# A fused attention and mixture-of-experts block: the experts' second products in three rounded passes, their low parts on POOL, and a new order of the work

## The chip, the cores and the metric

One Trainium2 chip, all 8 cores, each with one sequence of the batch and no exchange between cores. The metric is the device time in microseconds of the slowest core. Before: 269.72 us, the median of three runs (269.43 to 270.14).

## The reference, cut to what matters

Per core, `x` has 1024 tokens of 256 channels in fp32. A layer norm and three levels of overlapping windowed attention (windows of 128, 256 and 512) are followed by a residual; then a second layer norm and the experts:

```python
shared = silu(X @ sW1 + sb1) @ sW2 + sb2
logits = einsum('btd,ed->bte', X, routing_W) + expert_bias
activation = sqrt(softplus(logits))
combine = one_hot(top-2 of activation) * its value
hdn = silu(einsum('nd,edh->enh', Xf, rW1) + rb1)          # 8 experts, h = 128
y = einsum('enh,ehd->end', hdn, rW2) + rb2                # second products, d = 256
out = x + shared + einsum('ne,end->nd', combine, y)
```

The kernel treats the shared expert as a ninth one with the weight 1, so there are 9 experts of one shape (E1 = 9).

## The kernel before, in words

All engines walk one list of steps, `ORDER`, that is written out by hand as words; each engine does its own share of each step, in that order, and waits on semaphores. `steps_of` turns words into steps. Attention words: K and Q (projections), G (row maxima), D (the stacking DMAs, issued by SP at L531), ST (scores, L1130, and their exponentials on ACT, L733), the colon and the semicolon (sums and weighted values, L1156 and L1163), I, N, H (the inverse sum, the normalising, the split in a high part on ACT, L741, and a low part on POOL, L628). Additions of exponentials in pairs are POOL's, L643.

Expert words, for each of four groups g of 256 tokens (two tiles of 128): a (layer norm statistics, with POOL's power, L656 and L658), n (normalising on VectorE, DVE, L934), t (transposes and split), l (router logits), e, q and p (softplus and top 2, on ACT and small DVE operations), c (weights, POOL, L662 to L670), d (their transpose), b (broadcast of two experts' weights into a PSUM bank, L1279, and a copy of the bank into `hs` by ACT, L773), w (first products of one expert, six rounded fp32r passes of 256 columns, L1035, then ACT's tanh, L784, and two DVE operations, L996 and L998, that leave the weighted hidden values in `hs[:, e, :]`), y (second products of one tile for three experts, L1295; after the last three a product with the biases, L1298, and DVE's addition to `x1`, L1003). So `y3.12` is group 3, tile 1, last third. Once a group's two tiles are done, SP stores both, L573.

Everything that TensorE, PE, writes from steps with a bank goes over a ring of six PSUM banks once the scores are done. A step's bank is given by the order alone: the one that was used up longest ago. PE waits (`free`) until the last reader of the step that had the bank before is done.

The second products take `hs` and `w2_sb` as they are, in fp32. The first products and the output projection run three rounded passes: high by high, low by high, high by low.

The steps `PX` and `PY` load `x` and `w2`; `PW1`, `PWO` and `PR` prepare weights. The functions that the change touches are printed here:

Of the kernel before, what the change touches and what calls it, by code (L numbers as in the profile page):

```python
# [126 lines left out]
PR K6 M5 Q6 ST ; G6.1 R5 : ; D5.3 ST ST G6.0 : ST I ST N K7 ST Q7 D6.0 D6.1 H D6.2 D6.3 V11.2 D7.0 ST D7.1 M6 ST Z0
G7.1 ST : R6 : ; ; I L0 D7.2 N H G7.0 ST ST V11.0 K8 M7 Q8 ST ST ST G8.3 ; R7 : D8.0 D7.3 ST Z1 G8.0 ST L1 D8.1 D8.2
ST V20.0 ST ST G8.1 D8.3 ; ST ST : ST G8.2 X0 I ST Y0 ST ST K9 M8 Q9 N D9.0 R8 D9.1 : : H G9.0 ; ; L2 ST ST ST ST I
G9.1 N ST ST V20.2 ST H ST G9.2 ; ST ST ; G9.3 Y1 P1 ST X1 ST K10 D9.2 D9.3 K11 ST M9 Q10 ST ; D10.0 : R9 G10.3 ST Y2  # L130
ST Q11 ST ST ST G10.0 ST ST D10.1 : I ; ST N ST ST G10.1 H ST ST ; ; D10.2 ST G10.2 ST ST : ; D10.3 M10 ST R10 G11.3
ST ST V21.2 ; G11.1 ST : I ST ST X2 X3 N V21.0 ST ST G11.0 H ST ; ST D11.0 ST G11.2 ST O0 ST ST D11.1 a0 O2 n0 D11.2
ST a1 M11 ST ; ST t0 R11 : ST n1 ST D11.3 l0 p0 ; e0 q0.0 ST ST q0.1 t1 ST ; ST q0.2 ST : I ST ST N l1 ST ST : ; : c0
H ; d0 e1 ST ST q1.0 b0.0 q1.1 w0.0 ST p1 q1.2 b0.1 ST w0.1 ST w0.2 b0.2 ST w0.3 ST : ; : ; I c1 N b0.3 H w0.4 w0.5
# [1217 lines left out]
```

## Time and profile before

| | before |
|---|---|
| median of three runs | 269.72 us |
| the profiled execution | 272.58 us |
| its span on the slowest core (core 2) | 270.8 us |
| spans of the eight cores | 262.4 to 270.8 us |
| PE busy (share of the span) | 249.7 us (92%) |
| DVE busy | 190.8 us (70%) |
| ACT busy | 126.2 us (47%) |
| POOL busy | 79.6 us (29%) |

The profile is of one execution. Busy time says which engine has most to do; the waits, the chain and the windows say what ends last in each stage. Matmul records overlap, since each is counted to its modelled end: the distance from start to start is what a matmul costs PE. An fp32 matmul leaves two records, an fp32r matmul one.

### The profile page before, as it was taken

How to read it: one execution, taken by the hardware profiler on the slowest of the kernel's cores; microseconds unless marked ns; L12 is line 12 of the kernel's file. 1: busy time of each engine (PE TensorE's matmuls, PEld its weight loads, DVE VectorE, ACT ScalarE, POOL GpSimd, SP SyncE). 2: the span in 40 equal slices, each digit the busy share in tenths (PEclk: the TensorE clock that was granted, in tenths of full speed). 3: DMA queues.
4: the chain of work that ended last, by engine and by line, in shares of the span. 5: the costliest groups of instructions: out<-in, count | busy, mean ns of one | idle time of the engine just before them, and what ended most of it. 6: DMA issues, size and time to landing. Idle time of an engine off the chain costs nothing.

```text
span 270.8 us, 5443 instructions; the slowest of 8 cores (262.4 to 270.8 us)
## 1 busy us (share of the span) xinstructions
PE 249.7 (92%) x1976; PEld 182.5 (67%) x1976; DVE 190.8 (70%) x439; ACT 126.2 (47%) x245; POOL 79.6 (29%) x95
## 2 busy tenths in 40 slices
PE   6399999999899998899998999898999999999995
PEld 2168898888585866664564245543468999999994
DVE  1317827677867895789696967889588789695471
ACT  1035265353453735464585554556573245353430
POOL 8340000300110110011827586955652113250000
PEclk9959999999999999999799999999999999999999
DMA  5980896636794886895906960000000001010101
GB/s 72 286 288 13 179 204 147 138 68 142 165 202 105 179 187 156 222 233 115 243 2 175 213 140 2 0 1 2 1 2 0 0 4 39 1 41 0 41 0 39
DMA packets 16650, 27.40 MB, mean 101 GB/s; under 512 B 3323, under 2 KB 7025, under 8 KB 16625
## 3 DMA queue, kind: packets, MB, share of 16 engines
q1 hardware_dynamic: 16097, 26.95, 41.9%
q8 instruction: 16, 0.26, 0.4%
q10 hardware_dynamic: 528, 0.11, 0.2%
q14 instruction: 9, 0.07, 0.1%
HBM read 7.79 MB, written 1.05 MB: 33 GB/s over the span
## 4 chain that ended last, share of the span: by engine, by line
PE 64%; DVE 13%; SPq 8%; DMA 6%; issue 4%; ACT 3%; ACTq 0%; DVEq 0%
PE gen L1035 19%; PE gen L1295 10%; SPq L531 8%; PE st L1130 6%; PE o L1163 6%; DVE mx L839 6%; DMA late<-winT 4%; PE gen L1097 4%; PE sum L1163 3%; PE st L1035 3%; PE gen L1228 3%; DMA stacked<-pack 2%; PE st L1295 1%; DVE pack L831 1%; ACT probs L733 1%
## 5 line engine op out<-in xcount | busy, mean ns | idle before, releaser
L839 DVE TENSOR_REDUCE mx<-gen 128x1 f32<-128x512 f32 (+3 forms) x110 | 67.4, 673 | 20.8 <-PE gen L1097 20.7
L733 ACT ACTIVATE probs<-st 128x512 f32<-128x512 f32 (+2 forms) x112 | 60.6, 579 | 40.7 <-PE st L1130 34.7
L1130 PE MATMUL st<-stacked 97*128 97x512 f32 (+3 forms) x184 | 46.3, 348 | 5.4 <-ACT probs L733 3.8
L1130 PEld LDWEIGHTS st<-stacked 97*128 97x128 f32 x184 | 27.5, 190 | 23.8 <-issue 10.3
L628 POOL TENSOR_TENSOR xt_lo<-o_n,xt_hi 128x512 fp32r<-128x512 f32 (+2 forms) x12 | 14.3, 1188 | 85.7 <-ACT xt_hi L741 85.7
L1295 PE MATMUL gen<-late 128*128 128x256 f32 x126 | 30.1, 380 | 0.0
L643 POOL TENSOR_TENSOR late<-probs 128x512 f32<-128x512 f32 x18 | 22.8, 1288 | 18.7 <-ACT probs L733 12.0
L1163 PE MATMUL o<-probs,v_sb 128*32 128x512 f32 (+4 forms) x368 | 28.0, 418 | 0.0
L1295 PEld LDWEIGHTS gen<-late 128*128 128x128 f32 x126 | 22.7, 190 | 2.4
L996 DVE SCALAR_TENSOR_TENSOR th<-th,late 128x256 f32<-128x256 f32 x36 | 15.9, 441 | 9.4 <-ACT th L784 9.3
L662 POOL TENSOR_TENSOR cw<-sp,half 128x16 f32<-128x16 f32 x4 | 12.0, 2996 | 23.1 <-DVE sp L987 23.1
L1035 PE MATMUL gen<-xt_hi,wl_hi 128*128 128x448 f32 (+3 forms) x46 | 17.5, 381 | 0.8 <-DVE xt_lo L821 0.4
L1097 PE MATMUL gen<-pack 32*128 32x256 f32 (+2 forms) x176 | 14.6, 374 | 3.6 <-ACT v_sb L706 1.1
L784 ACT ACTIVATE th<-gen,b1h 128x256 f32<-128x256 f32 x26 | 12.4, 483 | 9.7 <-PE gen L1035 8.8
L701 ACT ACTIVATE pack<-gen,bcol 128x512 fp32r<-128x512 f32 x16 | 11.0, 688 | 12.5 <-PE gen L1035 10.9
L831 DVE SCALAR_TENSOR_TENSOR pack<-gen,bcol,pack 128x512 fp32r<-128x512 f32 x16 | 11.7, 745 | 6.8 <-ACT pack L701 6.7
L1163 PEld LDWEIGHTS o<-probs,v_sb 128*32 128x32 f32 x368 | 10.1, 109 | 9.3 <-issue 4.7
L1097 PEld LDWEIGHTS gen<-pack 32*128 32x128 f32 x176 | 7.8, 183 | 12.6 <-issue 11.3
L1035 PE MATMUL gen<-xt_hi,wl_lo 128*128 128x448 f32 (+3 forms) x46 | 16.2, 352 | 0.0
L1035 PE MATMUL gen<-xt_lo,wl_hi 128*128 128x448 f32 (+3 forms) x46 | 16.2, 352 | 0.0
L1163 PE MATMUL sum<-probs,ones 128*32 128x128 f32 (+4 forms) x272 | 15.6, 355 | 0.0
L1228 PE MATMUL gen<-late 128*128 128x512 f32 (+1 forms) x24 | 11.3, 621 | 4.4 <-DMA late<-winT 4.4
(203 smaller groups left out, 519.2 us busy)
## 6 DMA issues: line engine op xcount, KB each, us to landing
stacked<-pack SPq DMA_DIRECT2D x120, 128.0 KB, 2.5
late<-winT SPq DMA_DIRECT2D x3, 768.0 KB, 11.2
stacked<-pack SPq DMA_DIRECT2D x24, 96.0 KB, 2.3
late<-w SPq DMA_DIRECT2D x6, 384.0 KB, 4.4
late<-x SPq DMA_DIRECT2D x2, 512.0 KB, 4.5
out<-late SPq DMA_DIRECT2D x4, 256.0 KB, 2.1
late<-woutT SPq DMA_DIRECT2D x3, 256.0 KB, 11.1
probs<-x SPq DMA_DIRECT2D x2, 256.0 KB, 6.2
```

Source lines behind the costliest of these rows:

```text
L531: sy.dma_start(stacked[32 * r:32 * r + 32, slot(h), :, g, 0:n].bitcast(F32), pack[32 * g:32 * g + 32, h % 2, kp:qp + 1:qp - kp, 0:n].bitca ...
L643: gp.tensor_tensor(acc_of(op)[:, 0:qv], one, two, ALU.add).then_inc(ad_done, 1)
L733: ac.activation(queries(probs[:, (k - 1) % 2, g * BANK:(g + 1) * BANK]), queries(st[:, g % 2 * BANK:(g % 2 + 1) * BANK]), ACT.Exp, scale=S ...
L831: ve.scalar_tensor_tensor(per_window(pk[:, lo, 0:n], l, u), windows(bk[:, :], l, u), bias, per_window(pk[:, hi, 0:n], l, u).bitcast(F32), ...
L839: ve.tensor_reduce(mx[:, slot(number(l, u, hg)), t0:t0 + n], bk[:, 0:n * lev.width].rearrange("p (t k) -> p t k", k=lev.width), AX_X, ALU. ...
L996: ve.scalar_tensor_tensor(tanh, tanh, 1.0, hs[:, e, :], ALU.add, ALU.mult).then_inc(t1_done, 1)
L1035: last = te.matmul(dst, a(k), c(k), start=(n == 0), stop=(n == 3 * KD - 1))
L1097: last = te.matmul(bank_of((*op[:5], g))[:, t * lev.width:(t + 1) * lev.width], pack[rows, h % 2, Q_HI, j * P:(j + 1) * P], pack[rows, h % ...
L1130: last = te.matmul(st[:, c:c + qv], stacked[0:97, slot(h), 0, g, c0 + kt * P:c0 + (kt + 1) * P], stacked[0:97, slot(h), 1, g, c0:c0 + qv], ...
L1163: last = te.matmul(dst[32 * g:32 * g + 32, col:col + qv], v_sb[:, u, j, 32 * h:32 * h + 32] if kind == "PV" else ones[:, :], probs[:, (k - ...
L1228: last = te.matmul(bk[:, 0:cn], wout_st[l - 1][:, k, m * P:(m + 1) * P], win_st[l][:, k, c0:c0 + cn], start=(k == 0), stop=(k == KD - 1))
L1295: te.matmul(bk[:, 0:D], hs[:, e, t * P:(t + 1) * P], w2_sb[:, e, :], start=(e == 0), stop=False)
```

## The change

1. **Second products.** Each fp32 matmul of L1295 becomes three fp32r matmuls: high by high, high by low, low by high.
2. **`w2` in two parts.** A new step `P2` (`PW2`): ACT rounds all of `w2` (128x2304) into a stacking slot that is done with, DVE subtracts for the low part.
3. **`hs` in two parts.** New steps h (`HS`), three for a group, of three experts each (128x768): ACT rounds, POOL subtracts; the very last subtraction (group 3, last third) is DVE's. The parts lie in spent attention buffers, one set for all groups, so the rounding waits until the second products of the group before are done, and DVE's write into `hs` waits for POOL's subtraction of that third of the group before.
4. **The weights' copy is gone.** ACT no longer copies the bank of step b to `hs`; DVE's first operation (L996) reads the bank itself. The bank is held until its second expert's L996 and L998 are done.
5. **Stores by tile.** SP stores each tile as it is done: eight DMAs of 128 KB in place of four of 256 KB.
6. **Order.** The whole of `ORDER` is written anew, in the attention levels too.

```diff
-                if op[0] == "CB":
-                    e0 = 2 * op[2]
-                    ne = min(2, E1 - e0)
-                    act.wait_ge(f_ready, f_no[op])
-                    ac.activation(hs[:, e0:e0 + ne, :],
-                                  bank_of(op)[:, 0:ne * GN].rearrange("p (e n) -> p e n", n=GN),
-                                  ACT.Copy).then_inc(f_act, 1)
+                if op[0] == "PW2":
+                    act.wait_ge(w2_in, 16 * 3)
+                    act.wait_ge(st_ready, last_st(9))
+                    ac.activation(w2_hi, w2_sb, ACT.Copy).then_inc(w2_rounded, 1)
+                if op[0] == "HS":
+                    p = op[2]
+                    act.wait_ge(f_dve, f_dve_no[("W1", g, 3 * p + 2)])
+                    if g:
+                        act.wait_ge(f_ready, f_no[("W2", g - 1, GT - 1)])
+                        act.wait_ge(hl_done, W2_PARTS * (g - 1) + p + 1)
...
+                    ac.activation(hs_part(p, 0), hs[:, 3 * p:3 * p + 3, :], ACT.Copy).then_inc(hh_done, 1)
...
+                if op[0] == "HS" and op != LAST_HS:
+                    p = op[2]
+                    pool.wait_ge(hh_done, W2_PARTS * g + p + 1)
+                    gp.tensor_tensor(hs_part(p, 1), hs[:, 3 * p:3 * p + 3, :], hs_part(p, 0).bitcast(F32),
+                                     ALU.subtract).then_inc(hl_done, 1)
...
+                if op == LAST_HS:
+                    p = op[2]
+                    dve.wait_ge(hh_done, W2_PARTS * g + p + 1)
+                    ve.tensor_tensor(hs_part(p, 1), hs[:, 3 * p:3 * p + 3, :], hs_part(p, 0).bitcast(F32),
+                                     ALU.subtract).then_inc(last_lo, 1)
+                if op[0] == "PW2":
+                    dve.wait_ge(w2_rounded, 1)
+                    dve.wait_ge(st_ready, last_st(10))
+                    ve.tensor_tensor(w2_lo, w2_sb, w2_hi.bitcast(F32), ALU.subtract).then_inc(w2_split, 1)
...
-                    dve.wait_ge(f_act, f_act_no[("CB", g, e // 2)])
-                    ve.scalar_tensor_tensor(tanh, tanh, 1.0, hs[:, e, :], ALU.add, ALU.mult).then_inc(t1_done, 1)
+                    cb = ("CB", g, e // 2)
+                    dve.wait_ge(f_ready, f_no[cb])
+                    ve.scalar_tensor_tensor(tanh, tanh, 1.0, bank_of(cb)[:, e % 2 * GN:(e % 2 + 1) * GN],
+                                            ALU.add, ALU.mult).then_inc(t1_done, 1)
...
-                    pe.wait_ge(f_dve, f_dve_no[("W1", g, (part + 1) * E1 // W2_PARTS - 1)])
-                    for e in range(part * E1 // W2_PARTS, (part + 1) * E1 // W2_PARTS):
-                        te.matmul(bk[:, 0:D], hs[:, e, t * P:(t + 1) * P], w2_sb[:, e, :],
-                                  start=(e == 0), stop=False)
+                    if ("HS", g, part) == LAST_HS:
+                        pe.wait_ge(last_lo, 1)
+                    else:
+                        pe.wait_ge(hl_done, W2_PARTS * g + part + 1)
+                    rows = slice(t * P, (t + 1) * P)
+                    for j in range(3):
+                        e = 3 * part + j
+                        for n, (lo, w) in enumerate(((0, w2_hi), (0, w2_lo), (1, w2_hi))):
+                            te.matmul(bk[:, 0:D], hs_part(part, lo)[:, j, rows], w[:, e, :],
+                                      start=(e == 0 and n == 0), stop=False)
```

The new order from the end of the scores on (the last ST stands in its first line):

```
... ST ST : q1.2 ; : I ; N c1 b0.1 w0.2 w0.3 H b0.2 b0.3 w0.4 h0.0 w0.5
w0.6 w0.7 O4 b0.4 y0.00 d1 h0.1 a2 w0.8 n2 h0.2 O6 b1.0 y0.10 w1.0 w1.1 t2 a3 y0.01 b1.1 y0.02 l2 p2 w1.2 b1.2 w1.3 e2
q2.0 w1.4 y0.11 y0.12 h1.0 w1.5 q2.1 b1.3 q2.2 w1.6 b1.4 h1.1 n3 y1.10 w1.7 w1.8 t3 c2 y1.11 y1.00 l3 d2 h1.2 y1.01
b2.0 e3 q3.0 q3.1 q3.2 p3 y1.02 y1.12 w2.0 w2.1 b2.1 b2.2 w2.2 c3 w2.3 w2.4 h2.0 w2.5 b2.3 d3 w2.6 w2.7 b2.4 w2.8
y2.10 y2.00 h2.1 h2.2 b3.0 w3.0 w3.1 y2.01 b3.1 b3.2 y2.11 w3.2 y2.02 w3.3 w3.4 y2.12 h3.0 w3.5 b3.3 w3.6 b3.4 h3.1
w3.7 w3.8 y3.00 h3.2 y3.10 y3.11 y3.01 y3.02 y3.12
```

## Rows read from the trace of the kernel before

**Rows 1.** The cores: span, mean granted TensorE clock.
```profile
core 1: 262.4 us, clock 1.000
core 2: 270.8 us, clock 0.981
```
**Rows 2.** Windows: start:end, length, busy of PE, PEld, DVE, ACT, POOL, clock, DMA.
```profile
20.00:180.00 160.00, 149.88 (x1363) 104.50 (x1361) 122.16 (x222) 83.91 (x155) 43.04 (x38) 0.99 0.60 137
180.00:204.00 24.00, 23.05 (x169) 11.68 (x162) 18.68 (x66) 14.22 (x32) 14.55 (x16) 1.00 0.01 2
215.00:230.00 15.00, 15.00 (x107) 14.18 (x107) 13.08 (x50) 7.40 (x17) 3.04 (x3) 1.00 0.06 19
230.00:250.00 20.00, 20.00 (x136) 18.79 (x135) 14.01 (x50) 8.52 (x19) 5.57 (x10) 1.00 0.04 14
```
**Rows 3.** Windows of L1295 alone: length, busy of PE and PEld, clock, DMA.
```profile
215.00:230.00 15.00, 7.21 (x30) 5.41 (x30) 1.00 0.06 19
```
**Rows 4.** The chain of work that ended last, 205 to 218 us: start, us.
```profile
206.27 1.29 PE gen L1295 x6
207.57 2.18 PE st L1035 x18
...
214.64 0.23 PE st L1279 x2
```
**Rows 5.** Timeline, where a tile's last product hands over: start, us, engine.
```profile
219.91 0.47 PE L1298 MATMUL gen<-b_st,ct 128*128 128x256 f32 x1
...
220.21 0.28 PE L1262 MATMUL gen<-wr_both,x_hi 128*128 128x16 f32 x2
...
220.46 0.41 DVE L1003 TENSOR_TENSOR late<-gen,late 128x256 f32<-128x256 f32 x1
```
**Rows 6.** Groups by shape, ACT: busy, mean ns, idle before.
```profile
L773 ACT ACTIVATE late<-gen 128x512 f32<-128x512 f32 x8 | 4.7, 605 | 4.6 <-PE gen L1279 4.6
...
L753 ACT ACTIVATE w_hi<-late 128x2304 fp32r<-128x2304 f32 x1 | 2.1, 2130 | 0.0
```
**Rows 7.** Groups by shape, POOL.
```profile
L662 POOL TENSOR_TENSOR cw<-sp,half 128x16 f32<-128x16 f32 x4 | 12.0, 2996 | 23.1 <-DVE sp L987 23.1
L628 POOL TENSOR_TENSOR xt_lo<-o_n,xt_hi 128x512 fp32r<-128x512 f32 x8 | 10.2, 1279 | 54.4 <-ACT xt_hi L741 54.4
...
L628 POOL TENSOR_TENSOR xt_lo<-o_n,xt_hi 128x320 fp32r<-128x320 f32 x2 | 1.7, 868 | 23.2 <-ACT xt_hi L741 23.2
```
**Rows 8.** Groups by shape, DVE.
```profile
L998 DVE SCALAR_TENSOR_TENSOR late<-gen,small_w,th 128x256 f32<-128x256 f32 x26 | 12.6, 484 | 0.9
...
L908 DVE TENSOR_TENSOR w_lo<-late,w_hi 128x2304 fp32r<-128x2304 f32 x1 | 2.5, 2547 | 0.0
```
**Rows 9.** Timeline, two experts' DVE operations back to back.
```profile
258.04 0.42 DVE L996 SCALAR_TENSOR_TENSOR th<-th,late 128x256 f32<-128x256 f32 x1
...
258.49 0.48 DVE L998 SCALAR_TENSOR_TENSOR late<-gen,small_w,th 128x256 f32<-128x256 f32 x1
258.89 0.42 DVE L996 SCALAR_TENSOR_TENSOR th<-th,late 128x256 f32<-128x256 f32 x1
```
**Rows 10.** Windows of L996 alone: length, DVE busy and count, clock, DMA.
```profile
215.00:230.00 15.00, 3.36 (x8) 1.00 0.06 19
```
**Rows 11.** Timeline, DVE beside POOL, at 181 and 206 us.
```profile
180.71 3.84 POOL L643 TENSOR_TENSOR late<-probs 128x512 f32<-128x512 f32 x3
180.83 2.59 DVE L934 TENSOR_SCALAR xn<-late,mv,rs 128x256 f32<-128x256 f32 x2
...
206.06 1.27 POOL L628 TENSOR_TENSOR xt_lo<-o_n,xt_hi 128x512 fp32r<-128x512 f32 x1 [2.50 <-ACT xt_hi L741]
206.37 1.23 DVE L996 SCALAR_TENSOR_TENSOR th<-th,late 128x256 f32<-128x256 f32 x1 [1.06 <-ACT th L784]
```
**Rows 12.** The end: the chain's last piece, and the stores' issue to landing.
```profile
267.76 0.43 DVE late L1003
...
out<-late SPq DMA_DIRECT2D x4, 256.0 KB, 2.1
```

More of the change, by code:

```diff
@@ L146, in steps_of @@
     group = lambda h: (h // 4, h // 2 % 2, h % 2)
-    fills = {"PR": ("PR",), "P1": ("PW1",), "PO": ("PWO",)}
+    fills = {"PR": ("PR",), "P1": ("PW1",), "PO": ("PWO",), "P2": ("PW2",)}
     loads = dict(L="PL", Z="PX", Y="PY")
     sums = [b for b in bursts if summed_at(levels, b)]
-    small = dict(a="F1", n="FN", t="T2", l="LG", p="TP", e="EX", q="LP", c="CW", d="CT", b="CB", w="W1")
+    small = dict(a="F1", n="FN", t="T2", l="LG", p="TP", e="EX", q="LP", c="CW", d="CT", b="CB", w="W1", h="HS")
     groups = list(dict.fromkeys(b[:3] for b in bursts))
@@ L277, in block_kernel @@
     f_no = numbered(f_signals)
-    f_act_no = numbered([op for op in f_items if op[0] == "CB"])
     f_dve_no = numbered([op for op in f_items if op[0] != "CB"])
+    last_of = lambda cb: ("W1", cb[1], min(2 * cb[2] + 1, E1 - 1))
     pc_no = numbered([op for op in f_items if op[0] == "PC"])
@@ L287, in block_kernel @@
     last_at = {item_of(op): at for at, (is_fill, op) in enumerate(steps)}
+    for op in f_items:
+        if op[0] == "CB":
+            last_at[op] = max(last_at[op], last_at[last_of(op)])
     for at, (is_fill, op) in enumerate(steps):
@@ L397, in block_kernel, with hs_part @@
         b2_hi = late[0:C3, 7936:7936 + D]
+        S = [stacked[:, n, :, :, :].rearrange("p a b c -> p (a b c)") for n in range(2)]
+        w2_hi, w2_lo = (S[n][:, 0:E1 * D].rearrange("p (e d) -> p e d", e=E1) for n in range(2))
+        tail = pack[:, 0, :, :].rearrange("p a b -> p (a b)")
+        HP = 3 * GN
+        LAST_HS = ("HS", G - 1, W2_PARTS - 1)
+        def hs_part(p, lo):
+            a = S[lo][:, E1 * D + p * HP:E1 * D + (p + 1) * HP] if p < 2 else tail[:, lo * HP:(lo + 1) * HP]
+            return a.rearrange("p (e n) -> p e n", e=3)
         def bank(name):
@@ L569, in expert_op @@
                     sy.dma_start(w2_sb[:, part, :], w2[:, part, :]).then_inc(w2_in, 16)
-                if op[0] == "W2" and op[2:] == (GT - 1, W2_PARTS - 1):
-                    g = op[1]
+                if op[0] == "W2" and op[3] == W2_PARTS - 1:
+                    t = op[1] * GT + op[2]
                     sy.wait_ge(f_dve, f_dve_no[op[:3]])
-                    sy.dma_start(out.rearrange("(t p) d -> p t d", p=P)[:, g * GT:(g + 1) * GT, :],
-                                 x1[:, g * GT:(g + 1) * GT, :]).then_inc(out_done, 16)
+                    sy.dma_start(out.rearrange("(t p) d -> p t d", p=P)[:, t, :], x1[:, t, :]).then_inc(out_done, 16)
             walk(attn_op, expert_op)
-            sy.wait_ge(out_done, 16 * G)
+            sy.wait_ge(out_done, 16 * TT)
         @block.gpsimd
@@ L768, in expert_op @@
                     ac.activation(sp[:, 1, :, :], sp[:, 0, :, :], ACT.Exp, scale=-1.0).then_inc(e_done, 1)
-                if op[0] == "CB":
-                    e0 = 2 * op[2]
-                    ne = min(2, E1 - e0)
-                    act.wait_ge(f_ready, f_no[op])
-                    ac.activation(hs[:, e0:e0 + ne, :],
-                                  bank_of(op)[:, 0:ne * GN].rearrange("p (e n) -> p e n", n=GN),
-                                  ACT.Copy).then_inc(f_act, 1)
+                if op[0] == "PW2":
[8 more added lines that the diff above has]
+                        act.wait_ge(hl_done, W2_PARTS * (g - 1) + p + 1)
+                    elif p < 2:
+                        act.wait_ge(st_ready, last_st(10))
+                    else:
+                        act.wait_ge(a_dve, a_dve_no[("MT", 2, 1, 0)])
+                        for n in range(4):
+                            act.wait_ge(stack_in[slot(10)][n], STACK * (earlier(10) + 1))
+                    ac.activation(hs_part(p, 0), hs[:, 3 * p:3 * p + 3, :], ACT.Copy).then_inc(hh_done, 1)
                 if op[0] == "W1":
```

43 lines of the change are left out of this document (21 added, 22 removed).

## Prediction, made blind

> **What bounds the kernel now.** I read the cores first: the slowest has 270.8 us, the fastest 262.4 [rows 1]; the first lost clock and time early and the stages after 204 us are alike, so I work on core 2's trace and take differences, not levels. Then the windows. In 20 to 180 us PE is busy for 149.9 of 160 us, in 180 to 204 us for 23.05 of 24; in 215 to 250 us it is busy for every microsecond [rows 2]. The chain of work that ended last is PE's own instructions, one after the other, through the experts' stage [rows 4]. What follows PE's last product is short: an addition of 0.43 us and a store of 2.1 us [rows 12]. So from about 204 us on the kernel ends when PE has issued its work, and any microsecond taken from PE there is a microsecond of the kernel, as long as the other engines keep up. DVE is the next: 13.08 of 15 us in 215 to 230, 14.01 of 20 in 230 to 250 [rows 2].
>
> **The passes.** A third of a tile, three experts in fp32, leaves six records and costs PE 1.29 us; 18 rounded matmuls of the same 256 columns cost 2.18 us, that is 0.121 each, or 0.115 each without the wait at the first [rows 4]. Nine take 9 x 0.115 = 1.03 us. Each third saves 0.26 us; there are 24 thirds (4 groups, 2 tiles, 3 parts), so PE saves **6.2 us**. With 0.121 it would be 4.9 us; I take 0.115, since the weights and shapes are those of L1035 and nothing stands between. All of it lies after 204 us but a few thirds, and on the path. The broadcast b (0.23 us for two matmuls [rows 4]), w and the transposes are unchanged on PE.
>
> **ACT.** Removed: 20 copies of the banks, 16 of 0.605 us [rows 6] and 4 of half the size. Added: 12 roundings of 128x768. From 0.605 us at 512 and 2.13 us at 2304 columns the slope is 0.85 ns a column, so 0.82 us each. 9.8 us in place of about 11; ACT has 7.4 of 15 us to do there [rows 2], so in sum nothing. But a rounding is long, and the tanh of the next experts is queued behind it, 0.8 us at a time.
>
> **POOL.** Eleven subtractions of 128x768. From 0.868 us at 320 and 1.279 us at 512 columns [rows 7] the slope is 2.14 ns a column: 1.83 us each, 20 us in all, on an engine with 3.04 of 15 and 5.57 of 20 us [rows 2]. In sum it is hidden. In POOL's own queue they stand behind and ahead of c, whose power takes 3.0 us [rows 7], and of the norms' power (a). The chain is what counts: from the last hidden value of a third to its second product there is now a rounding (0.82), a subtraction (1.83) and two or three hand-overs.
>
> **Where that chain is not covered.** Signals first: the last product of a tile starts at 219.91, the next PE instruction at 220.21, DVE's answer at 220.46 [rows 5]; a reader starts 0.25 us after PE's next instruction. I take 0.1 us for each other hand-over, so rounding and subtraction are ready for PE about 0.25 + 0.82 + 0.1 + 1.83 + 0.1 = 3.1 us after PE went on. Then I walk along the new order. Since there is one set of parts, h1.0 can begin only when y0.12 is done, and the first user, y1.10, stands behind w1.5, b1.3, w1.6 and b1.4. With 0.69 us for a w (six matmuls) and 0.115 for each matmul of a b this cover is 0.69 + 0.23 + 0.69 + 0.12 = 1.73 us: PE waits **about 1.4 us**. After y1.12 a whole group of w stands ahead of y2.10, and POOL is ready. After y2.12 the cover ahead of y3.00 is 0.69 + 0.23 + 0.69 + 0.12 + 1.38 = 3.1 us, even with the chain: nothing, or some 0.2 us. At the end, w3.8's tanh, two DVE operations, the rounding and DVE's own subtraction (128x768; 0.9 us, scaled from 2.547 us at 2304 [rows 8]) take about 0.5 + 0.9 + 0.8 + 0.9 and signals, with DVE and ACT a little behind: some 4.3 us against four thirds of 1.03: 0.2 us.
>
> **DVE.** L996 now reads PSUM, like L998 at 0.484 us [rows 8]. Its pair runs in 0.85 us from start to start, 0.45 and 0.40 [rows 9]; I add 0.07 us for each of 36. Nothing or 0.1 are the bounds. In 215 to 230 us there are eight of them [rows 10] and five thirds (30 of L1295's records [rows 3], six for each): DVE goes from 13.08 to 13.6 us and PE from 15.0 to 13.7. There DVE is as long as PE, and whatever comes in lumps (the norm, the router's small operations, the top 2) delays a w, which holds a bank. The banks are tighter too: that of a b is held until both its experts are through. By walking the order I find three such places: t3 behind n3 and the router of group 2, about 0.5 us; y1.02, whose subtraction stands in POOL behind the last one and c2, 0.3 us; b2.4 and w2.8, behind nine experts in a row at 0.92 us on DVE against 0.81 on PE, 0.3 us. Together **1.1 us**. Where c stands ahead of h on POOL it costs no more than that, as a group's w lie between.
>
> **Beside POOL.** While POOL added at 180.71 to 184.55, two DVE operations took 2.59 us together; L996, 0.42 us elsewhere [rows 9], started at 206.37, ended just after L628 and took 1.23 us [rows 11]. Both worked from SBUF alone. L998, with an operand in PSUM, shows nothing of it: single ones are at 0.48 us and so is the mean of 26 [rows 8, 9]. So the move of L996 to the bank takes away 36 meetings with POOL's subtractions; what is left to meet are the norm's scaling, the router's chain and the top 2, at most some 1 us each. The Trainium skill ("SBUF — State Buffer", the section "SBUF: two separate sides") calls the pair of ports that DVE and POOL share an exclusive lock, held for a whole instruction; by that rule each of the eleven long subtractions could hold up DVE for 1.8 us. The trace agrees for additions and stretches. In this order most of them lie beside w steps, so I take 0.3 us of PE time, with 0 and 3 as bounds.
>
> **Other parts.** P2 costs ACT 2.1 us and DVE 2.5 us [rows 6, 8] among the last scores. ACT has 14.2 and DVE 18.7 of 24 us there [rows 2]; behind it in ACT's queue are exponentials, but PE has the logits, two score steps and three sum or value steps (4 us) before it needs them. I take 0.2 us; with that cover gone, 2. The last store is half as large: a gain of 0.1 us at most, the other store before it costs SP an issue that nobody waits for. The attention levels are reordered too. They hold 10.1 + 0.95 us of PE's idle time after 20 us [rows 2]; I see no pattern in the new order that takes or adds much, two w fewer stand among the last scores, and price it at 0, between -2 and +2 us. The two dropped waits on ACT cost nothing.
>
> **The sum.** -6.2 + 1.4 + 0.4 (y3.00 and the end) + 1.1 + 0.3 + 0.2 - 0.1 = -2.9; DVE's banks will not all meet in the worst way, as I laid each lump end to end, so I take -3.3 us. On the profiled execution that is 272.6 to 269.3. It ran 2.9 us above the median of the runs, and I subtract from the median: 269.7 - 3.3 = **266.4 us**.
>
> **Rivals.**
> - *All of it arrives*: the waits vanish in the slack of a few tenths everywhere; 269.7 - 6.2 = 263.5 us. For it: PE has not one wait after 204 us now. Against it: the cover at y1.10 is 1.4 us short by rows.
> - *The lock or DVE's queue eats most*: each of four meetings (n3, the router's chain of two groups, the top 2) delays DVE by about 1 us where it is as long as PE, half of which PE feels: 2.0 us more, 268.4 us. For it: the meetings at 181 and 206 us [rows 11]. By the lock rule of the Trainium skill this is how it would come out. Against: the order keeps q3 and p3 ahead of the next h.
> - *Slower: the strips serialise.* One set of parts and POOL in the chain: if a subtraction had to wait as L996 did beside L628, 0.8 us [rows 9, 11], at some eight thirds with no cover left, it would be 6.4 us more: 266.4 + 6.4 = 272.8 us. It decides from 0.5 us of added wait for each of the 12 strips on. The attention part losing 3 us or more gives the same sign. Against: the eight subtractions of 512 columns have a mean of 1.28 us, as long as the one at 206 us [rows 7, 11].
> - *The passes do not get cheaper*: would need 0.14 us for a rounded matmul; L1035 speaks against it [rows 4].
>
> **Chances.** Forecast, 264.6 to 268.2: 0.48. All of it, below 264.6: 0.17. Most eaten, 268.2 to 268.9: 0.12. Within 0.8 us of now (0.3%, about what a measurement of this kernel can tell from no change): 0.11. Slower: 0.12. That makes faster 0.77, same 0.11, slower 0.12. The range for 8 in 10 leaves out the far end of "all of it" and the worst of "slower": 263.2 to 270.6 us.
>
> **What would show it.** L1295 with 216 records for 24 thirds, 0.115 us apart; POOL's subtractions at 1.83 us; one PE wait of over 1 us on POOL ahead of the first third of group 1; short PE waits on DVE about group 2; L996 near 0.48 us and never above 0.6. The prediction is wrong if PE's idle time before 204 us moves by more than 2 us, if POOL's operations stretch, or if PE shows no wait after 204 us.

## The result, and the profile after

The changed kernel took **276.21 us** (median of 5 runs), the kernel before in the same session 270.14: a ratio of 1.015, 95% interval 1.009 to 1.022. It is slower; the forecast of 266.4 us and the range of 263.2 to 270.6 us both miss it. (Every ratio here leaves out the executions in which one die of the chip ran at a lower clock, two of the five for the changed kernel, while the medians in microseconds count all of them, so where the two disagree the ratio is the one to go by.)

The cores of the profiled execution, beside [rows 1]:

```profile
core 0: 269.9 us, clock 0.987
...
core 6: 267.2 us, clock 0.987
core 7: 274.0 us, clock 0.969
```

The stretches of [rows 2], on core 7 (columns as there):

```profile
20.00:180.00 160.00, 149.69 (x1362) 102.75 (x1361) 123.55 (x217) 84.70 (x156) 46.92 (x42) 1.00 0.61 137
180.00:204.00 24.00, 23.56 (x133) 11.48 (x136) 17.36 (x61) 13.59 (x27) 7.16 (x9) 0.79 0.01 1
215.00:230.00 15.00, 14.26 (x122) 14.05 (x121) 12.41 (x44) 6.37 (x14) 5.22 (x6) 1.00 0.06 19
230.00:250.00 20.00, 17.52 (x145) 17.04 (x146) 17.12 (x57) 7.91 (x16) 13.22 (x14) 1.00 0.04 14
```

PE is as busy in 180 to 204 us as it was, at a granted clock of 0.79 where it had 1.00, and it idles in the experts' stage, where it had not one gap. The groups that answer to [rows 6 to 8]: the rounding on ACT, the subtraction on POOL (eight of the eleven; the three that write `pack` have 1.84 us), the first of two DVE operations with its operand now in PSUM, and the smaller store.

```profile
L673 POOL TENSOR_TENSOR stacked<-late,stacked 128x768 fp32r<-128x768 f32 x8 | 14.8, 1848 | 16.6 <-ACT stacked L806 16.6
L1037 DVE SCALAR_TENSOR_TENSOR th<-th,gen 128x256 f32<-128x256 f32 x28 | 11.6, 413 | 3.9 <-ACT th L815 3.8
L806 ACT ACTIVATE stacked<-late 128x768 fp32r<-128x768 f32 x8 | 6.7, 842 | 2.9 <-issue 1.8 <-PE gen L1346 0.8
...
out<-late SPq DMA_DIRECT2D x8, 128.0 KB, 1.7
```

The waits of PE on core 7 (who waited for whom: total, times, longest). The third, fourth and last rows are new; the first two belong to the program's start (the first is 0.7 us on core 6).

```profile
PE gen L1270 <- DMA late<-winT: 4.7, 1, 4.7
PE st L1057 <- POOL ident L609: 2.6, 1, 2.6
PE gen L1295 <- DVE xn L974: 2.2, 1, 2.2
PE st L1295 <- DVE xn L974: 1.9, 1, 1.9
...
PE gen L1343 <- POOL stacked L673: 1.2, 1, 1.2
```

**Where the time went.** I cut every core's trace at three landmarks that both kernels have: M0 and M11, the first and the last row maximum handed over, and PV, the last value product; then comes the stage up to the last bias product of the experts. From the timelines (us; the range is over cores):

```
                          to M0        M0-M11        M11-PV       clock there    stage     rest
before, 8 cores        23.7-29.5    147.2-150.0       23.5           1.00      64.2-64.3    3.5
after, cores 0 and 6   27.3, 28.4   151.7, 148.0   22.3, 22.3        1.00        65.6       2.9
after, other six       26.4-30.8    147.8-150.5     23.8-27.0     0.81-0.93    65.3-66.9    2.9
after, core 7             30.8         147.9          27.0           0.81        65.4       2.9
```

The start varies by 4 to 6.5 us between the cores of one execution (M0 at 23.6 to 31.3 us over the whole study), so I compare from M0 on. Core 6, the one core of after whose clock is 1.00 from M0 to the end, takes 267.2 - 28.4 = 238.8 us; before, the seven such cores took 238.5 to 239.9, median 239.0. **Where no clock is lost the change gives 0.2 us, where 3.3 were forecast** (one core against seven, and the seven spread over 1.4 us). The slowest core, 7, takes 274.0 - 30.8 = 243.2, 4.4 us more than core 6, all of it from M11 to PV: six of eight cores lose 1.5 to 4.7 us there against core 6, and the slowest core is the time. Core 7 is the slowest by its late start as well; cores 2 and 4 take longer from M0 on, 244.3 and 244.2 us, since their clock was low for 3.4 us in the attention levels too (from 84.5 and from 44.0 us; single cores of before and of e12 have such falls as well). Over all eight cores the median from M0 to the end is 242.8 us, and was 239.1: 3.7 us more, near the 4.1 us that the ratio gives.

The new order has moved two w and two broadcasts b from ahead of PV to behind it, 2 x 0.69 + 2 x 0.23 = 1.84 us of PE's work. Like for like, the stage had 64.2 + 1.8 = 66.0 us before and has 65.6: 0.4 gained. From M0 to PV, PE was idle for 9.2 to 10.7 us before on the seven cores (median 9.8) and is for 10.5 on core 6: under 1 us lost, by the median. The times say the same: the seven took 170.7 to 172.2 us there (median 171.3), core 6 takes 170.4 with 1.84 us less work. What follows the last product is 0.6 us shorter.

**The attention part.** The timeline of core 7 just ahead of t0, the first group's transposes (start, us, engine; in brackets the engine's idle time before it and what ended it):

```profile
175.99 2.74 DVE L974 TENSOR_SCALAR xn<-late,mv,rs 128x256 f32<-128x256 f32 x2 [1.21 <-issue]
176.04 3.82 POOL L659 TENSOR_TENSOR late<-probs 128x512 f32<-128x512 f32 x3
...
176.37 0.28 PE L1150 MATMUL gen<-ident,mx 128*16 128x128 f32 x1
178.65 0.27 DVE L878 TENSOR_SCALAR nm<-gen 16x128 fp32r<-16x128 f32 x1
...
178.88 0.63 PE L1295 MATMUL gen<-ident,xn 128*128 128x128 f32 x4 [2.23 <-DVE xn L974]
```

The scaling n0 (L974; 0.73 us elsewhere) starts beside three additions on POOL and takes 2.74 us; t0 stands right behind it, and PE idles 2.23 us. All eight cores have this same wait. Then the clock (windows of 1 us, columns as in [rows 2]; the granted clock is the last number but two):

```profile
177.00:178.00 1.00, 0.00 (x0) 0.00 (x0) 1.00 (x2) 0.42 (x1) 1.00 (x2) 1.00 0.00 0
178.00:179.00 1.00, 0.12 (x1) 0.16 (x2) 0.92 (x2) 0.00 (x0) 1.00 (x2) 1.00 0.00 0
179.00:180.00 1.00, 1.00 (x10) 1.00 (x10) 0.00 (x0) 0.46 (x1) 0.86 (x1) 1.00 0.00 0
180.00:181.00 1.00, 1.00 (x7) 1.00 (x7) 0.69 (x1) 0.14 (x1) 0.00 (x0) 0.53 0.04 8
181.00:182.00 1.00, 1.00 (x6) 0.90 (x5) 0.47 (x1) 0.04 (x1) 0.00 (x0) 0.50 0.00 0
```

It stays at 0.50 (the lower of its two levels, 1.2 GHz) to 187 us and falls once more from 193 to 197; matmuls of 256 columns are then 0.21 us apart instead of 0.115. On cores 1, 3, 4, 5 and 7 a fall of 3.4 to 10.2 us starts within 1.2 us of t0; on core 2 the first starts 12 us behind it, and cores 0 and 6 have none. In the kernel before such a meeting existed as well (the second row of [rows 11], and 2.58 or 2.59 us on every core), but it was n1's, and PE had score and value steps to do meanwhile.

**The experts' stage**, on core 6, which lost no clock there. The timeline at group 1's first third:

```profile
221.75 1.82 POOL L673 TENSOR_TENSOR stacked<-late,stacked 128x768 fp32r<-128x768 f32 x1 [5.13 <-ACT stacked L806]
...
222.93 3.33 DVE L1022 SCALAR_TENSOR_TENSOR sp<-sp 128x16 f32<-128x16 f32 x6
223.05 0.84 ACT L806 ACTIVATE stacked<-late 128x768 fp32r<-128x768 f32 x1
...
223.72 1.30 PE L1343 MATMUL gen<-stacked 128*128 128x256 f32 x9 [1.22 <-POOL stacked L673]
223.97 1.84 POOL L673 TENSOR_TENSOR stacked<-late,stacked 128x768 fp32r<-128x768 f32 x1 [0.39 <-ACT stacked L806]
...
227.44 0.73 DVE L974 TENSOR_SCALAR xn<-late,mv,rs 128x256 f32<-128x256 f32 x2
...
228.32 0.63 PE L1295 MATMUL st<-ident,xn 128*128 128x128 f32 x4 [1.93 <-DVE xn L974]
```

Two losses, both near POOL. y1.10 waits 1.22 us for its subtraction. And the router's six tiny operations (L1022), 1.23 us elsewhere (the next group's row below), take 3.33 us while POOL subtracts; n3 (L974) is queued behind them, and t3 on PE waits 1.93 us. On core 2 the clock falls right behind that wait, from 231.3 to 234.7 us, which is why its stage takes 66.9 us.

```profile
233.97 1.23 DVE L1022 SCALAR_TENSOR_TENSOR sp<-sp 128x16 f32<-128x16 f32 x6
```

### The profile page after: what moved, and what is told of

The parts are those of the page before. It is cut to its first block and busy times, and to the rows that moved or that the text cites. A ratio compares the mean times of both kernels' runs of the same rounds, so it can differ in the third digit from the quotient of the medians.

```text
span 274.0 us, 5622 instructions; the slowest of 8 cores (267.2 to 274.0 us)
## 1 busy us (share of the span) xinstructions
PE 250.0 (91%) x2048; PEld 182.0 (66%) x2048; DVE 197.5 (72%) x441; ACT 128.7 (47%) x238; POOL 99.3 (36%) x106
## 5 line engine op out<-in xcount | busy, mean ns | idle before, releaser
L870 DVE TENSOR_REDUCE mx<-gen 128x1 f32<-128x512 f32 (+3 forms) x108 | 66.1, 673 | 17.6 <-PE gen L1141 16.6
L1172 PE MATMUL st<-stacked 97*128 97x512 f32 (+3 forms) x184 | 47.9, 354 | 1.6 <-ACT probs L754 1.3
L1172 PEld LDWEIGHTS st<-stacked 97*128 97x128 f32 x184 | 27.7, 190 | 26.5 <-ACT probs L754 12.8
L1205 PE MATMUL o<-probs,v_sb 128*32 128x512 f32 (+4 forms) x368 | 30.0, 439 | 0.3 <-ACT probs L754 0.3
L673 POOL TENSOR_TENSOR stacked<-late,stacked 128x768 fp32r<-128x768 f32 x8 | 14.8, 1848 | 16.6 <-ACT stacked L806 16.6
L815 ACT ACTIVATE th<-gen,b1h 128x256 f32<-128x256 f32 x23 | 10.7, 475 | 16.0 <-PE gen L1079 15.8
L1270 PE MATMUL gen<-late 128*128 128x512 f32 (+1 forms) x28 | 13.6, 623 | 4.8 <-DMA late<-winT 4.7
L1205 PE MATMUL sum<-probs,ones 128*32 128x128 f32 (+4 forms) x272 | 16.7, 369 | 0.0
L683 POOL TENSOR_TENSOR cw<-sp,half 128x16 f32<-128x16 f32 x4 | 11.6, 2907 | 12.4 <-DVE sp L1027 12.4
L1079 PE MATMUL gen<-wl_hi,xt_hi 128*128 128x256 f32 x46 | 13.8, 300 | 0.9 <-DVE mx L870 0.7
L727 ACT ACTIVATE v_sb<-gen 128x512 f32<-128x512 f32 (+1 forms) x12 | 7.0, 580 | 16.1 <-PE gen L1079 16.1
```

Of the source, the lines that this page charges most:

```text
L673: gp.tensor_tensor(hs_part(p, 1), hs[:, 3 * p:3 * p + 3, :], hs_part(p, 0).bitcast(F32), ALU.subtract).then_inc(hl_done, 1)
L815: ac.activation(th[:, (g * E1 + e) % TH, :], bank_of(op)[:, 0:GN], ACT.Tanh, bias=b1h[:, e:e + 1], scale=0.5).then_inc(th_done, 1)
L870: ve.tensor_reduce(mx[:, slot(number(l, u, hg)), t0:t0 + n], bk[:, 0:n * lev.width].rearrange("p (t k) -> p t k", k=lev.width), AX_X, ALU. ...
L1079: last = te.matmul(dst, a(k), c(k), start=(n == 0), stop=(n == 3 * KD - 1))
L1172: last = te.matmul(st[:, c:c + qv], stacked[0:97, slot(h), 0, g, c0 + kt * P:c0 + (kt + 1) * P], stacked[0:97, slot(h), 1, g, c0:c0 + qv], ...
L1205: last = te.matmul(dst[32 * g:32 * g + 32, col:col + qv], v_sb[:, u, j, 32 * h:32 * h + 32] if kind == "PV" else ones[:, :], probs[:, (k - ...
```

## The experiments

Ratios are to the kernel before in the same session; the two numbers in "M11-PV" and "stage" (PV to the last bias product) are read as above.

**e1: which half of the change costs.** The changed code, with the order of before up to the last score step, P2 behind l1, and the changed tail.

```diff
-ST n0 M11 t0 R11 O2 ST a1 l0 ; p0 ST e0 n1 D11.3 q0.0 : q0.1 ...
+ST ST D11.1 a0 O2 n0 D11.2 ST a1 M11 ST ; ST t0 R11 : ST n1 ST D11.3 l0 p0 ; ... l1 P2 ST ST : ; : c0 H ; d0 e1 ...
```

> The changed kernel with the order of before up to the last score step (P2 put behind l1), and the new order from there on. Theory A, the loss lies in the new order of the attention levels (median core: the twelfth row-maximum hand-over 2.7 us later, the end of the scores 3.9 us later in spite of 1.8 us less work ahead of it): 269 to 271 us, the clock of the late scores at 1.0 on nearly all cores as in before. Rival B, the new operations themselves (P2, the experts' stage) cost it: 274 to 276 us as the changed kernel. Experts' stage, from the last value product to the last bias product, 65 us under both.

Measured: 276.40 us, ratio 1.013 [1.007, 1.020]. The clock is 1.00 on all eight cores from M11 to PV, so the falls in that stretch come with the new order, but it takes 26.5 us everywhere, 3.0 more than in the same order before. The stage, with 1.8 us less work in it, takes 64.5 us on four cores and 66.0 or 66.1 on the other four, where the clock falls right behind t3's wait of 1.9 us (core 5: from 231.1 to 234.5 us). The time was missed; PE has waits from M11 to PV that I had not counted (core 4):

```profile
PE gen L1321 <- DVE late L1042: 1.2, 1, 1.2
PE gen L1314 <- POOL cst L691: 0.8, 1, 0.8
PE st L1172 <- ACT probs L754: 0.6, 1, 0.6
PE gen L1079 <- DVE late L1042: 0.5, 1, 0.5
```

The first and the last are the banks: b's is now held until both its experts are through DVE (L1042).

**e2: the new order alone.** The code of before, in the new order up to the last score step, its own tail.

> The kernel of before, fp32 second products, with the new order up to the last score step (without P2) and its own from there on. Theory A: 273 to 275 us, and the granted clock below 1.0 in the late scores on several cores. Rival B: 269 to 271 us, clock as before.

Measured: 277.86 us, 1.023 [1.017, 1.029], above both ranges. Clock falls to 0.83 to 0.94 on six cores, 27.5 to 30.7 us from M11 to PV. The stage is that of before, 64.2. So the order makes the falls, without any pass, rounding or subtraction. Not all of the time is the clock's: the two cores without a fall take 26.1 us from M11 to PV and 173.9 and 174.2 us from M0 to PV, 2.6 us and more above the median of before, and where the two orders were joined PE has a wait of its own (core 2):

```profile
PE st L1279 <- ACT probs L733: 1.2, 1, 1.2
```

**e8: n0 and t0 moved together.** The code and order of before; n0 and M11 are moved to stand right ahead of t0, as in the new order, and a1 right behind it.

```diff
-O0 ST ST D11.1 a0 O2 n0 D11.2 ST a1 M11 ST ; ST t0 R11 : ST n1
+O0 ST ST D11.1 a0 O2 D11.2 ST ST ; ST n0 M11 t0 a1 R11 : ST n1
```

> The kernel of before, with only n0 moved later, to right ahead of M11, and t0 and a1 right behind it, so that the norm's scaling meets POOL's additions of the last score burst and PE has nothing between. Theory E: PE idles for 2 us at t0, the granted clock falls on several cores afterwards, and the kernel is 3 to 5 us slower than before. Rival F: slower by the wait alone, 2 us or less, with the clock at 1.0.

Measured: 275.77 us, from a single execution and so without an interval. On all eight cores M11 to PV takes 28.9 to 29.5 us at a mean clock of 0.88, against 23.5 at 1.00, and from M0 to the end the cores take 244.2 to 247.9 us. Here n0 itself is free (0.73 us) and it is n1 that meets POOL and keeps t1 waiting:

```profile
180.19 1.26 POOL L643 TENSOR_TENSOR late<-probs 128x512 f32<-128x512 f32 x1
180.31 2.56 DVE L934 TENSOR_SCALAR xn<-late,mv,rs 128x256 f32<-128x256 f32 x2 [2.47 <-issue]
...
183.01 1.09 PE L1253 MATMUL gen<-ident,xn 128*128 128x128 f32 x4 [3.28 <-DVE xn L934]
184.28 0.77 PE L1130 MATMUL st<-stacked 97*128 97x512 f32 x1 [0.18 <-ACT probs L733]
```

Four records of t1 take 1.09 us in place of 0.63: the clock is down right after the wait of 3.3 us. A few words of the order cost 5.4 to 6.0 us in that stretch.

**e5: t0 later.** R11 and O2 stand between n0 and t0.

```diff
-ST n0 M11 t0 R11 O2 ST a1 l0 ; p0
+ST n0 M11 R11 O2 ST t0 a1 ; l0 p0
```

> The changed kernel with t0 moved three steps back, behind O2 and the next score step (and l0 behind the next value step). Theory E: in the changed kernel n0's scaling meets POOL's three additions (2.7 us in place of 0.7), PE has nothing but t0 to do and stands idle for 2.2 us, and the granted clock then falls to half for some 5 to 10 us on six of eight cores. Here PE has 1.8 us of other work: its wait at t0 falls below 0.6 us, the clock of the late scores is 1.0 on nearly all cores, that stage (twelfth row-maximum hand-over to the last value product) is 22 us or less on all of them, and the slowest core gains 3 to 4 us: 271 to 272 us. Rival F, the clock falls there for the load as such, not for the idle stretch: the clock still falls on several cores and the time is within 1 us of the changed kernel's.

Measured: 272.21 us, 1.004 [0.999, 1.009]. Five cores 22.9 to 23.0 us, but two 24.5 and 24.6 and one 27.3 (clock 0.75): the wait is broken up into four of 0.4 to 1.0 us, and on four cores (one of the five, core 7, among them) the clock still falls, on core 4 from 180.6 to 194.2 us. So a wait of 2.2 us is not needed for a fall.

**e6: PE kept busy.** Five fp32 matmuls, whose result nobody reads, ahead of t0.

```diff
-ST n0 M11 t0 R11
+ST n0 M11 W5 t0 R11
```

> The changed kernel with five matmuls of 256 fp32 columns put ahead of t0, whose result nobody reads: DVE's and POOL's meeting is as before, PE works instead of standing idle. Theory E: stage of 22.3 to 22.8 us on all cores, clock 1.0, 271 to 272 us, as if the wait cost nothing but its own length. Rival F: clock falls as in the changed kernel, 274 to 276 us.

Measured: 273.44 us, 1.003 [1.000, 1.007]. M11 to PV is 22.6 or 22.7 us with a clock of 1.00 on **all eight cores**, with t0 as late as it was. The wait as such cost little (239.0 to 240.1 us from M0 to the end on cores 1 and 4 to 7; core 0 lost clock behind t3's wait, cores 2 and 3 from 14 to 173 us); it was the clock behind it that cost. The gap on core 1, filled:

```profile
174.98 2.43 PE L1221 MATMUL st<-ident 128*128 128x256 f32 x10 [0.34 <-ACT probs L754]
177.24 0.60 PE L1295 MATMUL gen<-ident,xn 128*128 128x128 f32 x4
```

The kernels of this study can be counted. The changed one, e2, and e3, e4, e9, e10 and e11 (below) have the gap of 2.2 us unfilled: on 44 of their 56 cores a fall starts within 1.2 us of t0. In before, e1, e6, e12 and e13 nothing like that gap stands there, and none of 40 cores has a fall within 5 us of t0.

**e4: short subtractions.** POOL subtracts 8 of 256 columns, and the third pass reads the rounded part in place of the low one, so the low part of the hidden values is left out of all but the last third.

```diff
-                    gp.tensor_tensor(hs_part(p, 1), hs[:, 3 * p:3 * p + 3, :], hs_part(p, 0).bitcast(F32),
-                                     ALU.subtract).then_inc(hl_done, 1)
+                    gp.tensor_tensor(hs_part(p, 1)[:, :, 0:8], hs[:, 3 * p:3 * p + 3, 0:8],
+                                     hs_part(p, 0)[:, :, 0:8].bitcast(F32), ALU.subtract).then_inc(hl_done, 1)
```

> The changed kernel with POOL's eleven subtractions cut to 8 of each 256 columns, and the third pass run on the high part again, so PE's work and the order are kept; the low part of the hidden values is left out of the result but for the last third. Theory C: both of PE's long waits (1.2 us at y1.10, 1.9 us at t3) shrink to less than 0.5 us each, and the kernel gains 2.5 to 3 us; what is left against before is in the attention levels. Rival D: under 1 us of gain, since DVE and the banks set the pace.

Measured: 273.66 us, 1.004 [0.999, 1.009]; stage 63.1 to 63.5, **2.3 us less**. The wait at y1.10 is gone and t3's is 1.3 us, not below 0.5 as I expected. The router's six operations are back at their usual length, 2.1 us less (core 3), and PE, which no longer waits at y1.10, comes to t3 earlier:

```profile
225.57 1.22 DVE L1022 SCALAR_TENSOR_TENSOR sp<-sp 128x16 f32<-128x16 f32 x6
```

**e9: short DVE.** The first of the two DVE operations on 8 of 256 columns, which leaves the weights out of most of the result.

```diff
-                    ve.scalar_tensor_tensor(tanh, tanh, 1.0, bank_of(cb)[:, e % 2 * GN:(e % 2 + 1) * GN],
+                    ve.scalar_tensor_tensor(tanh[:, 0:8], tanh[:, 0:8], 1.0, bank_of(cb)[:, e % 2 * GN:e % 2 * GN + 8],
```

> The changed kernel with the first of DVE's two operations of each expert (L1037) cut to 8 of 256 columns, so that the weights are left out of most of the result; order, PE's work and POOL's subtractions as they are. Theory D, DVE is as long as PE in the middle groups (2.8 to 2.9 of 3 us busy about 224 to 230 us): with some 9 us less work for it, the wait at t3 goes and the experts' stage falls from 65.6 to 62.5 us or less, the wait at y1.10 (1.2 us, on POOL) staying. Theory C, the ports alone: the router's chain is still held up by POOL and t3 still waits over 1.4 us; the stage stays above 64 us. The late scores' clock as in the changed kernel, so the whole gains no more than the stage.

Measured: 273.13 us, 1.011 [1.007, 1.015]; stage 65.3 to 65.5, as good as nothing. While the subtractions are long, DVE's length isn't what holds PE: the waits on POOL and behind n3 stay.

```profile
PE st L1295 <- DVE xn L974: 1.6, 1, 1.6
PE gen L1343 <- POOL stacked L673: 1.2, 1, 1.2
PE st L1295 <- DVE late L907: 0.8, 1, 0.8
```

**e10: both of them** (the edits of e4 and e9).

> Both cuts together, POOL's subtractions to 8 of 256 columns and DVE's first operation to 8: the low part of the hidden values and most of the weights are left out of the result. PE then has nobody to wait for after the scores: the stage shows PE's own work, by either theory 60.5 to 61.5 us, against 66.0 for the same work with fp32 products (64.2 us in the kernel before and 1.8 us of w and b that now lie behind the last value product).

Measured once, 272.05 us: stage 61.9 us on all cores, with one wait of 0.8 us (t3). Beside e4 the shorter DVE operations now bring 1.3 us. So PE's own work is some 61.1 us, against 66.0 with fp32 products.

**e11: fp32 products** in the changed kernel; roundings and subtractions still run, nobody reads the low parts.

```diff
-                        for n, (lo, w) in enumerate(((0, w2_hi), (0, w2_lo), (1, w2_hi))):
-                            te.matmul(bk[:, 0:D], hs_part(part, lo)[:, j, rows], w[:, e, :],
-                                      start=(e == 0 and n == 0), stop=False)
+                        te.matmul(bk[:, 0:D], hs_part(part, 0).bitcast(F32)[:, j, rows], w2_sb[:, e, :],
+                                  start=(e == 0), stop=False)
```

> The changed kernel with all its new operations, waits and its order, but each second product again one fp32 matmul, of the rounded high part of the hidden values and the fp32 w2, so their low part is left out of the result. It shows what the three passes alone bring where they stand. PE has 24 x 0.22 = 5.3 us more work. If PE set the end everywhere the stage would be 65.6 + 5.3 = 70.9 us; since PE now waits over 3 us for POOL and DVE, theories C and D both give 67.5 to 69.5 us. Rival: 71 us.

Measured: 280.98 us, 1.035 [1.028, 1.042]; stage 70.1 to 70.5, some 4.7 us more than after's 65.6 and above the 67.5 to 69.5 expected, and the waits of 1.7 (t3) and 1.2 us (POOL) stay. That is nearer to the number of the rival: the passes' gain arrives nearly whole, and the waits are a cost on top of it and not a bound that swallows it.

**e3 and e7: moving the router's chain and n3.** e3 puts the router's small operations ahead of the first subtraction of group 1; e7, beside e5's edit, puts n3 behind p2.

```diff
-q2.0 w1.4 y0.11 y0.12 h1.0 w1.5 q2.1 b1.3 q2.2 w1.6
+q2.0 q2.1 q2.2 w1.4 y0.11 y0.12 h1.0 w1.5 b1.3 w1.6
```

> The changed kernel with q2.1 and q2.2 moved to right behind q2.0, ahead of h1.0. Theory C, the router's chain of six small DVE operations is held up by POOL's two subtractions (3.33 us in place of 1.2) and t3 waits for it: that chain takes 1.2 us, PE's wait of 1.9 us at t3 falls below 0.5 us, and the kernel gains 1.5 us. Rival D, DVE is simply full there: the wait stays above 1.4 us and the time is the same within 0.5 us.

> e5 with n3 moved ahead to p2, so that the norm's scaling of group 3 is done before POOL's subtractions of group 1 begin, and y1.01 ahead of d2. Theory C in a narrower form: t3's wait of 1.9 us on DVE's scaling comes from the router's chain being held up by the subtractions and the scaling queued behind it; with the scaling out of that queue the wait goes, and the experts' stage falls from 65.6 to about 64 us. Rival D, DVE is full: a wait of the same length turns up at another bank, 65.3 us or more.

Measured: e3 275.89 us, 1.017 [1.011, 1.022], stage 66.5 to 66.8; e7 272.88 us, 1.006 [1.002, 1.009], stage 65.4 to 65.5. In both t3's wait on xn shrinks or goes and others appear, in e3 `PE gen L1321 <- DVE late L1042` of 2.1 us, in e7 two of 1.2 and 0.6 us on DVE. In e3 the six operations do get out of POOL's way (1.23 us), but the next DVE operations then meet the two subtractions (core 1):

```profile
221.84 1.81 POOL L673 TENSOR_TENSOR stacked<-late,stacked 128x768 fp32r<-128x768 f32 x1 [5.14 <-ACT stacked L806]
221.87 1.81 DVE L1027 SCALAR_TENSOR_TENSOR sp<-lgp,sp 128x16 f32<-128x16 f32 x1
...
226.47 2.23 DVE L974 TENSOR_SCALAR xn<-late,mv,rs 128x256 f32<-128x256 f32 x2
```

L1027 takes 0.18 us elsewhere, L974 0.73. On six cores of e3 the clock falls behind the wait of 2.1 us besides (core 0: from 225.4 to 228.8 us), and there PE's idle time in the stage is 2.3 us, less than after's 3.2, though the stage is longer. In e7 the six operations still take 3.33 us, and the bank that PE waits for is freed by a DVE operation behind them. So what is moved out of a meeting with POOL leaves the next operation of the queue in it.

**e12: the two stores alone**, in the kernel before.

```diff
-                if op[0] == "W2" and op[2:] == (GT - 1, W2_PARTS - 1):
+                if op[0] == "W2" and op[3] == W2_PARTS - 1:
```

> The kernel of before with the one part of the change that costs nothing, a store for each tile. From the last bias product to the end it takes 2.9 us, as in the changed kernel, in place of 3.5: 0.6 us or 0.2% faster. Rival: the stores are bounded by their fixed cost and the whole is the same within 0.1 us.

Measured: 270.23 us, 1.001 [0.998, 1.004]. What follows the last bias product is 3.0 or 3.1 us in place of 3.5.

**e13: a version from what was learned.** e6, and the two thirds of group 1 whose subtractions meet the router's chain as plain fp32 products.

```diff
+        FP32 = (("HS", 1, 0), ("HS", 1, 1))
...
+                    elif ("HS", g, part) in FP32:
+                        pe.wait_ge(f_dve, f_dve_no[("W1", g, 3 * part + 2)])
...
+                        if ("HS", g, part) in FP32:
+                            te.matmul(bk[:, 0:D], hs[:, e, rows], w2_sb[:, e, :], start=(e == 0), stop=False)
+                            continue
```

> The changed kernel with PE kept busy ahead of t0 (as in e6_pe_kept_busy), and the first two thirds of group 1 as plain fp32 products, whose rounding and subtraction are left at 8 of 256 columns (nobody reads them); the result is the whole one. Theory C (the two waits of the experts' stage come from the two long subtractions at 221 to 226 us): both go, 1.2 and about 1.5 of 2 us, and four thirds cost 0.22 more each, 0.9: PV to the last bias product 63.5 to 64.2, and 90.3 us behind the last row maximum in place of 91.2 before; time 1 to 2 us under the kernel before in cores that lose no clock earlier, ratio about 0.995. Rival (DVE's own queue sets t3): only the 1.2 goes, 65.3.

Measured: **269.85 us, 0.996 [0.993, 0.999]**, the only kernel of the study that beats the one before (270.54 us there), by 0.4%. The stage takes 63.6 to 63.9 us, within 63.5 to 64.2 as the theory of the two subtractions said, and four thirds in it are dearer. On five cores M11 to PV is 22.7 us; on three it is 24.4 with a clock of 0.93, from a fall that starts 12 us behind t0. All that PE still waits for from 172 us on, on core 3:

```profile
PE st L1298 <- DVE xn L977: 0.9, 1, 0.9
PE st L1224 <- ACT probs L756: 0.3, 1, 0.3
PE st L1175 <- ACT probs L756: 0.3, 1, 0.3
```

**e14 and e15: the passes in the old order of the scores**, with the fp32 thirds of e13, P2 behind w0.3 (e14) or behind q1.2 (e15).

> The scores' order of the kernel before, P2 not behind l1 but behind the last w ahead of the value products, with the two fp32 thirds of e13. No wait that costs clock is in that order, so all cores at 1.00 from the last row maximum on. If P2's 3.0 us of e1_old_scores came from its place among the scores: 23.5 to 24 from there to PV, and 63 to 64 for the rest of PE's work, 0.996 of the time before. If PV's normalisation waits for its 2.5 us on DVE: 25 to 26 and a ratio of 1.003.

> As e14, with P2 behind q1.2, between the last score steps. Nearer to the exponentials that PE waits for, so 24 to 25.5 us to PV if P2's place among ACT's exponentials is what cost; as e14 else.

Measured: e14 274.56 us, 1.011 [1.006, 1.016], M11 to PV 26.6 or 26.7 us on six cores; e15 275.36 us, 1.018 [1.013, 1.022], 29.3 to 30.1 us, with a wait for the bank of 3.6 us. Both missed what was expected. Moving P2 does not give the 3.0 us of e1 back; as each new place has waits of its own and no kernel was run without P2, how much of the 3.0 us is P2's is not shown. On core 4 of e14 the wait of e1 for b's bank is still there, and one behind P2's new place:

```profile
PE gen L1324 <- DVE late L1045: 1.2, 1, 1.2
PE sum L1208 <- ACT probs L756: 1.0, 1, 1.0
```

## Why the prediction was wrong

**The step that failed** is this one, of "Other parts": "The attention levels are reordered too. [...] I see no pattern in the new order that takes or adds much, two w fewer stand among the last scores, and price it at 0, between -2 and +2 us." From M0 to PV core 7 takes 174.9 us; the cores of before whose clock was whole there took 170.7 to 172.2, with 1.84 us more work. I priced idle time, and PE's idle time did rise by 1 us at most; what I left out is that a single gap of 2.2 us is followed, on most cores, by a stretch at half clock. The pattern was in the new order, three words long, n0 M11 t0: a DVE operation on SBUF alone, placed beside POOL's additions, with PE's next work right behind. [rows 11] gave the price of that meeting, 2.59 us in place of 0.74. I used that row for the experts' stage and not for the attention part.

Point by point, for the rest:

- *The passes.* 6.2 us forecast. A third takes 1.07 us, not 1.03, and 24 x 0.22 is 5.3; by e11 they bring 4.7 us, by e10's floor 66.0 - 61.1 = 4.9. A term over-sized by 1 to 1.5 us: I took the 0.115 us between rounded matmuls and left out the step from third to third.
- *y1.10's wait on POOL*, 1.4 us: measured 1.2. Rounding 0.84 (0.82 forecast) and subtraction 1.85 (1.83) were right.
- *t3 behind n3 and the router*, about 0.5 us: measured 1.9. This is the second mis-sized step. I gave the meetings with POOL 0.3 us in all because "in this order most of them lie beside w steps"; it is q2's six operations that stood beside two subtractions, 2.1 us longer than alone. Summed with the passes: -4.9 + 1.2 + 1.9, and 62.3 us of PE's busy time in place of 61.1, makes -0.6, near the 0.4 gained that was measured; where that 1.2 us of busy time comes from the trace doesn't show.
- *The rival "the lock or DVE's queue eats most"*, 268.4 us, was the right mechanism for the experts' stage. The Trainium skill ("SBUF — State Buffer", the section "SBUF: two separate sides"), cited there for the ports that DVE and POOL share, agrees with L974 (2.74 and 0.73 us) and L1022 (3.33 and 1.23 us). That the lock lasts for every instruction of POOL the trace does not bear out: the same L974, from SBUF alone, took its usual 0.73 us at 227.44 in the middle of POOL's power (L683, 2.90 us from 226.75, core 6).
- *L996 at 0.07 us more*: its median is 413 ns on PSUM and was 417 ns on SBUF, and it never takes over 0.42 us beside a subtraction. The move cost nothing. That it "takes away 36 meetings" was too much: before, one of the 36 was held up (1.23 us, the one of [rows 11], which lifts their mean to 441 ns), and how many would have met the long subtractions from SBUF was not run.
- *P2*, 0.2 us: in the new order no wait of PE leads to it, and PE's idle time from M0 to PV grew by less than the one wait of 2.2 us. That it is cheap in any place doesn't follow: in e14 and e15 it has a wait of its own or lengthens the bank's.
- *Banks*: y1.02, b2.4 and w2.8 show no wait. The held bank of b costs PE time in the old order of the scores only (1.2 and 0.5 us in e1, 1.2 in e14, 3.6 in e15).
- *The last store*: -0.1 forecast, -0.6 us in the rest of the span, of which e12 shows 0.4.
- *The rival "slower: the strips serialise"* gave the sign and not the cause: there is one wait on POOL, not eight. Its bound was off as well: for "slower", past 270.5 us, 4.1 us over 12 strips were enough, 0.34 us each and not 0.5.

I had written that the prediction would be wrong if PE's idle time ahead of 204 us moved by more than 2 us. It moved by 1 us at most, so that sign would have passed; the column to look at was the clock.

**What stays open.** Why the clock falls right behind the gap on five cores and not on cores 0, 2 and 6, whose gap is the same 2.2 us (core 2's fall 12 us behind t0 stands where e13's three cores have theirs without any gap ahead, so it may not be the gap's); why it falls on core 4 of e5 behind waits of 1.0 us; and why on e13's core 5 and not on its core 4, with the same two waits of 0.3 us from 170 to 215 us, and 24.4 and 22.7 us. How the 2.3 us of e4 divide between the length of the chain through POOL and the held-up chain of the router: e4, e9 and e10 (2.3, 0.2 and 3.7 us) show that POOL's part is needed, not its split; the 2.1 us by which the six operations are shorter in e4 make that chain the likelier part. And whether the passes could be had with DVE or ACT making the low parts in slack was not tried.

## What to carry to other kernels

When a hand-written order is changed, look for the places where the engine that sets the end waits for a DVE operation on SBUF alone that runs beside a long addition or subtraction of POOL, in every stage and not only in the one that the change is for: what the wait costs is its length and the clock that can go after it. If such a wait can't be removed, cover it, even with work that is thrown away (e6: 239.0 to 240.1 us from M0 on against 238.8, where others lost up to 4.7). A split of work by precision needn't be all or nothing: leaving two of twelve parts in fp32 cost some 0.9 us (four thirds at 0.22) and shortened the stage by 1.7 (65.6 to 63.9), so it gave back 2.6.

## What was unexpected of the hardware

- After 2.2 us without a matmul PE was back at work at 178.9 us, and from 180 us on the granted clock was 0.50 for some 7 us (core 7; 44 of the 56 cores with this gap had a fall that started within 1.2 us of t0). Matmuls in the gap kept it at 1.00 in all eight (e6).
- Six DVE operations of 128x16, 1.23 us together, took 3.33 us beside two subtractions of POOL, while a DVE operation of 128x256 with one operand in PSUM started 0.13 us after a subtraction and took its usual 0.42 us (core 7 of after):

```profile
210.75 1.87 POOL L673 TENSOR_TENSOR stacked<-late,stacked 128x768 fp32r<-128x768 f32 x1
210.88 0.42 DVE L1037 SCALAR_TENSOR_TENSOR th<-th,gen 128x256 f32<-128x256 f32 x1 [0.16 <-ACT th L815]
```
